# Block attention residual with LayerNorm: the scale and the shift applied in PSUM (VectorE multiply, TensorE accumulate, ScalarE copy) in place of two VectorE passes over SBUF

## Chip, cores and metric

One core of one Trainium2 chip. The metric is the device time of one execution in microseconds (us).

## What is computed

x is 4 x 1024 x 1024 fp32, four batches b of 1024 positions with 1024 channels (H); Wk and Wo are 1024 x 1024. For each batch:

```
blocks = sums of x over 8 blocks of 128 positions         # 8 x 1024
keys   = blocks @ Wk.T, divided by their rms, times rms_weight
attn   = softmax(keys @ cond[1])                          # 8 numbers
P      = (attn @ blocks) @ Wo.T                           # one row of 1024, the same for all positions
y      = x + P
out    = x + (y - mean(y)) / sqrt(var(y) + 1e-6) * gamma + beta
```

The last line is, per position p with r = 1/sqrt(var + 1e-6) and m = -mean: out = x * (1 + r gamma) + (r (P gamma) + r m gamma + beta). The factor of x and the term added are each a sum of few products (a number of the position) x (a row over the channels), so TensorE makes both as matmuls of small rank: A = 1 + r gamma, and C = the rest, and out = x * A + C.

## The kernel before

The work is cut into 32 tiles of 128 positions x 1024 channels, t = 8 b + j, eight tiles for each batch. All of x lies in SBUF (X); the kernel works in place and stores from there. Wk and Wo are loaded into the places of batches 2 and 3, transposed by TensorE and copied to WkT and WoT (first 45 us or so); then x of batches 2 and 3 is loaded there.

For each batch there is a chain that ends with the row P. On TensorE: `sums` (block sums, L666), `sums_t`, `keys`, `values` (L694), `rows`, `attn_col`, `p_rows` (L729), `c_rows`. On ScalarE: `r_copy`, `kk_sum` (square sum of the keys, L353), `key_rms` (logarithm and exponential, L358 and L360), `softmax_exp` (L364), `v_copy`, `p_copy` (P to SBUF as Pb, L369), `neg_mu`. On VectorE: `rt_copy`, `score` (L508), `row_a`, `row_b`, `row_c` (ten operations on 1 x 8 numbers in SBUF, L521 to L551), `col_a`, `col_b`, `rc_copy` (the rows of C to ROWS, L584).

For each tile: GpSimd adds Pb to x into one of two buffers x2 (`add_p`, L277); ScalarE squares that with a sum (`square`, L383) and sums rows of x of a later tile (`rowsum`, L335); after each group of four tiles ScalarE makes a first 1/sqrt (`first_rstd`) and GpSimd refines it and splits it into bf16 parts (`stats`, ten small operations, L288 to L311). TensorE turns these into LT (`stat_rows`, copied by VectorE in `lt_copy`, L590), and makes A(t) into psA and C(t) into psC: each two matmuls of 96 rows and 512 columns (`outer`, L763). VectorE does `mult` (X = X * psA, L594) and `add` (X = X + psC, L599), and SyncE stores pairs of tiles as they are done.

The rows of C of one batch lie in ROWS at partitions 0 to 31 or 64 to 95, by turns (C_AT), the rows of A at 32 to 63. LT holds zeros in the block that is not meant, so all 96 rows can be contracted.

psA and psC have one buffer each (two banks). A(t) waits until `mult(t-1)` has read psA, C(t) until `add(t-1)` has read psC.

The order on each engine is written out by hand. The loop over t is the frame, and two places, 2t and 2t+1, lie in each turn of it; `chain_steps(place)` puts a step of batch c there by START[c] plus the numbers in TE (TensorE) and VE (VectorE). On ScalarE the numbers R_AT, KK_AT, RMS_AT, EXP_AT and P_AT say at which t a step of batch c stands. An engine works through its list strictly in order, so a step waits for all that stands ahead of it. Batch 2's keys stand at t = 2 to 4 on TensorE, its square sum at t = 10 on ScalarE, its row steps at t = 5 and 6 on VectorE, p_rows(2) at t = 8, p_copy(2) at t = 14 on ScalarE. For batch 3: keys at t = 10 to 12, square sum at t = 18, row steps at t = 13 and 14, softmax_exp(3) at t = 20, p_rows(3) at t = 16, p_copy(3) at t = 22. The row sums end with t = 21.

## Time and profile before

| | |
|---|---|
| time of three runs | 190.57, 190.65 and 190.91 us, median 190.65 |
| profiled execution | span 189.1 us; its own time is not listed beside it |
| TensorE busy | 153.2 us (81%) |
| VectorE busy | 125.8 us (67%) |
| ScalarE busy | 101.1 us (53%) |
| GpSimd busy | 96.0 us (51%) |
| mean granted TensorE clock | 0.777 |
| HBM | 25.18 MB read, 16.78 MB written |

The span runs from the first to the last instruction of the profiled execution. The granted clock is 1.0 at 2.4 GHz and 0.5 at 1.2 GHz. A row of a timeline gives the start and the length in us, the line, the operation, what it writes and reads, and how often; PE is TensorE's matmuls, PEld its weight loads, DVE VectorE, ACT ScalarE, POOL GpSimd. What stands in square brackets is idle time before it and who ended it. Matmuls are pipelined: two that follow each other overlap in the records.

### The profile page before, as it was taken

How to read it: one execution, taken by the hardware profiler on the slowest of the kernel's cores; microseconds unless marked ns; L12 is line 12 of the kernel's file. 1: busy time of each engine (PE TensorE's matmuls, PEld its weight loads, DVE VectorE, ACT ScalarE, POOL GpSimd, SP SyncE). 2: the span in 40 equal slices, each digit the busy share in tenths (PEclk: the TensorE clock that was granted, in tenths of full speed). 3: DMA queues.
4: the chain of work that ended last, by engine and by line, in shares of the span. 5: the costliest groups of instructions: out<-in, count | busy, mean ns of one | idle time of the engine just before them, and what ended most of it. 6: DMA issues, size and time to landing. Idle time of an engine off the chain costs nothing.

```text
span 189.1 us, 3361 instructions
## 1 busy us (share of the span) xinstructions
PE 153.2 (81%) x1249; PEld 65.6 (35%) x1249; DVE 125.8 (67%) x199; ACT 101.1 (53%) x209; POOL 96.0 (51%) x134
## 2 busy tenths in 40 slices
PE   3998999999597698898918989992697969877860
PEld 1223989884254134343302435330141201102100
DVE  0312744762105754969998299999939999997982
ACT  2183962549792677996910696980946262530000
POOL 7100000002976885798970079978228998940000
PEclk9999999999999965799985558999555555555555
DMA  5999999999999700324105052350405325555456
GB/s 167 400 414 414 411 407 410 406 406 409 406 409 406 283 0 0 138 89 185 40 0 222 0 205 97 147 225 0 186 36 221 159 85 212 211 225 222 191 211 264
DMA packets 10831, 42.17 MB, mean 223 GB/s; under 512 B 552, under 2 KB 576, under 8 KB 10816
## 3 DMA queue, kind: packets, MB, share of 16 engines
q1 hardware_dynamic: 10816, 41.96, 55.9%
q8 instruction: 10, 0.16, 0.4%
q14 instruction: 5, 0.04, 0.1%
HBM read 25.18 MB, written 16.78 MB: 222 GB/s over the span
## 4 chain that ended last, share of the span: by engine, by line
PE 31%; DVE 19%; POOL 19%; DMA 11%; issue 7%; ACT 7%; SPq 4%; POOLq 0%; ACTq 0%; DVEq 0%
POOL x L277 15%; DMA X<-in_L_cond_Wo_dram 11%; PE psB L694 8%; PE psC L763 7%; DVE X L599 6%; PE psA L763 3%; PE psB L729 3%; SPq L222 3%; ACT x L383 3%; DVE ROWS L533 3%; PE psA L784 2%; DVE X L594 2%; PE psC L784 2%; PE psB L675 2%; DVE ROWS L535 1%
## 5 line engine op out<-in xcount | busy, mean ns | idle before, releaser
L277 POOL TENSOR_TENSOR x<-X,Pb 128x1024 f32<-128x1024 f32 x32 | 75.0, 2367 | 62.5 <-ACT Pb L369 56.8
L599 DVE TENSOR_TENSOR X<-X,psC 128x1024 f32<-128x1024 f32 x32 | 39.0, 1219 | 12.9 <-PE psC L763 11.9
L383 ACT ACTIVATE x<-x,negmu 128x1024 f32<-128x1024 f32 x32 | 36.6, 1143 | 16.5 <-POOL x L277 16.2
L763 PE MATMUL psC<-ROWS,LT 96*128 96x512 bf16 x64 | 29.3, 555 | 17.5 <-DVE X L599 17.5
L594 DVE TENSOR_TENSOR X<-X,psA 128x1024 f32<-128x1024 f32 x32 | 38.9, 1216 | 4.1 <-PE psA L763 3.9
L335 ACT ACTIVATE rowjunk<-X 128x1024 bf16<-128x1024 f32 x32 | 33.6, 1050 | 7.8 <-DMA X<-in_x_dram 7.5
L763 PE MATMUL psA<-ROWS,LT 96*128 96x512 bf16 x64 | 28.2, 536 | 3.5 <-DVE LT L590 2.1
L675 PE MATMUL psB<-X,ones 128*32 128x512 f32 x128 | 18.2, 684 | 0.0
L763 PEld LDWEIGHTS psC<-ROWS,LT 96*128 96x128 bf16 x64 | 5.0, 114 | 36.4 <-issue 36.0
L694 PE MATMUL psB<-WkT,rT 128*32 128x256 f32 (+1 forms) x320 | 17.5, 356 | 0.0
L694 PE MATMUL psB<-WoT,rT 128*32 128x256 f32 (+1 forms) x320 | 16.3, 339 | 0.0
L763 PEld LDWEIGHTS psA<-ROWS,LT 96*128 96x128 bf16 x64 | 4.9, 109 | 23.6 <-issue 18.2
L694 PEld LDWEIGHTS psB<-WkT,rT 128*32 128x32 f32 x320 | 9.8, 114 | 5.5 <-issue 2.7
L694 PEld LDWEIGHTS psB<-WoT,rT 128*32 128x32 f32 x320 | 9.5, 109 | 4.7 <-issue 2.7
L795 PE MATMUL psC<-ROWS 96*128 96x512 bf16 x22 | 8.1, 539 | 2.9 <-POOL ROWS L246 2.9
L784 PE MATMUL psA<-identF,X 128*128 128x128 f32 x64 | 8.5, 276 | 0.5 <-DVE WoT L607 0.2
L364 ACT ACTIVATE ROWS<-ROWS 1x8 f32<-1x8 f32 x4 | 0.8, 205 | 14.5 <-DVE ROWS L542 14.5
L784 PE MATMUL psC<-identF,X 128*128 128x128 f32 x64 | 8.3, 272 | 0.0
L607 DVE COPY WoT<-psC 128x512 f32<-128x512 f32 x8 | 5.2, 686 | 4.1 <-PE psC L784 4.0
L607 DVE COPY WkT<-psC 128x512 f32<-128x512 f32 x8 | 5.2, 686 | 3.7 <-PE psC L784 3.7
L504 DVE COPY rT<-psB 128x128 f32<-128x128 f32 x8 | 1.9, 284 | 8.5 <-PE psB L685 8.5
L729 PE MATMUL psB<-Pb,attn 32*128 32x256 f32 x24 | 7.3, 708 | 0.3
(117 smaller groups left out, 166.3 us busy)
## 6 DMA issues: line engine op xcount, KB each, us to landing
X<-in_x_dram SPq DMA_DIRECT2D x8, 2048.0 KB, 23.2
out_dram<-X SPq DMA_DIRECT2D x15, 1024.0 KB, 4.0
X<-in_L_cond_Wk_dram SPq DMA_DIRECT2D x4, 1024.0 KB, 16.6
X<-in_L_cond_Wo_dram SPq DMA_DIRECT2D x4, 1024.0 KB, 20.1
out_dram<-X SPq DMA_DIRECT2D x2, 512.0 KB, 2.8
x<-in_L_cond_ln_gamma_dram SPq DMA_DIRECT2D x1, 4.0 KB
x<-in_L_cond_ln_beta_dram SPq DMA_DIRECT2D x1, 4.0 KB
x<-in_cond_dram SPq DMA_DIRECT2D x1, 4.0 KB
```

The source lines that it names most:

```text
L277: pool.tensor_tensor(x2[:, t % 2, :], X[:, t * H:(t + 1) * H], Pb[:, (t // NT % 2) * H:(t // NT % 2 + 1) * H], ALU.add).then_inc(x2_done, 1)
L335: act.activation(rowjunk[:, :], x_tile(b, j), ACT.Copy, scale=-1.0 / H, accum_out=negx[:, bass.ds(b * NT + j, 1)]).then_inc(rowsum_done, 1)
L383: act.activation(x2[:, j % 2, :], x2[:, j % 2, :], ACT.Square, bias=negmu[:, bass.ds(b * NT + j, 1)], accum_out=sqs[:, bass.ds(b * NT + j, ...
L594: dve.tensor_tensor(x_tile(b, j), x_tile(b, j), psA[:, :], ALU.mult).then_inc(mult_done, 1)
L599: dve.tensor_tensor(x_tile(b, j), x_tile(b, j), psC[:, :], ALU.add).then_inc(final_done, 1)
L607: dve.tensor_copy(WT[:, 4 * h:4 * h + 4, k * P:(k + 1) * P], psC[:, h * HALF:(h + 1) * HALF].rearrange("p (c k) -> p c k", c=4)).then_inc( ...
L675: last = mm(psB[32 * q:32 * q + 32, 0:HALF], ones[:, 3 - i:35 - i], X[:, at:at + HALF], start=(i == 0), stop=(i == NT // 2 - 1))
L694: last = mm(psB[32 * q:32 * q + 32, at + lo:at + lo + n], rT[:, c, :], WT[:, c, k:k + n], start=(c == 0), stop=(c == HC - 1))
L729: mm((psB if b else psA)[:, q * QK:(q + 1) * QK], attn[32 * q:32 * q + 32, :], Pb[32 * q:32 * q + 32, at:at + QK], start=True, stop=True). ...
L763: last = mm(ps[:, f * HALF:(f + 1) * HALF], LT[:, j // G, (j % G) * P:(j % G + 1) * P], ROWS[0:K3, at + f * HALF:at + (f + 1) * HALF], sta ...
L784: last = nc.tensor.transpose(ps[:, c * P:(c + 1) * P], X[:, at:at + P], identF[:, :])
L795: mm(psC[:, 0:HALF], ROWS[0:K3, 0:P], ROWS[0:K3, 0:HALF], start=True, stop=True)
```

## The change

- psA and psC become two slots, taken by turns by whole tiles: tile t has slot t mod 2 for A and for C.
- A(t) is written with a start flag and without a stop; it waits for `final_done` of tile t-2. VectorE's `mult` writes its product back into the slot. C(t) waits for `mult_done` of its own tile and is accumulated onto the product.
- ScalarE's new `evacuate(t)` copies the slot to X and sets `final_done`. In ScalarE's list the copy of tile t-7 stands right behind the square of tile t (LAG = 7), the last seven behind the loop. VectorE's `add` is gone.
- A and C contract 32 rows each (partitions 32 to 63 for A, 0 to 31 or 64 to 95 for C) where they contracted 96.
- TensorE's order within a turn becomes C(t-1), A(t), statistics, chain steps (C(0) between the two places of t = 1), where it was A(t), statistics, chain steps with C(t-1) between the two places.
- `rc_copy` of batches 2 and 3 waits for the C tiles up to the last but one batch, and C waits for `rc_ready` at the first tile of a batch.

```diff
--- before.py
+++ after.py
@@ -184,6 +184,8 @@
 
 
         START = {1: -10, 2: 4, 3: 20}
+        LAG = 7
+        slots = (psA, psC)
         TE = dict(sums_t=-1, keys=1, values=6, rows=8, sums=8, attn=11, p_rows=12, c_rows=17)
         VE = dict(rt_copy=-1, score=6, row_a=7, row_b=8, row_c=9, col_a=10, col_b=15, rc_copy=18)
         R_AT = {1: 0, 2: 4, 3: 13}
@@ -422,11 +424,17 @@
             neg_mu(0)
             rowsum(1, 2)
             summed = NT + 3
+            def evacuate(t):
+                act.wait_ge(c_ready, t + 1)
+                act.activation(x_tile(0, t), slots[t % 2][:, :], ACT.Copy).then_inc(final_done, 1)
+
             for t in range(B * NT):
                 b, j = divmod(t, NT)
                 if t and j == 0:
                     neg_mu(b)
                 square(b, j)
+                if t >= LAG:
+                    evacuate(t - LAG)
                 if j % G == G - 1:
                     first_rstd(b, j // G)
                 for c in range(1, B):
@@ -445,6 +453,8 @@
                     if summed < B * NT:
                         rowsum(*divmod(summed, NT))
                         summed += 1
+            for t in range(B * NT - LAG, B * NT):
+                evacuate(t)
 
 
         @block.vector
@@ -576,10 +586,10 @@
                                      ppp[:, :, :].rearrange("p j c -> p c j").unsqueeze(2)
                                      .broadcast_to([P, HC, 3, 3])))
 
-            def rc_copy(b, t=None):
+            def rc_copy(b):
                 dve.wait_ge(rc_psum, b + 1)
-                if t is not None:
-                    dve.wait_ge(c_ready, t)
+                if b >= 2:
+                    dve.wait_ge(c_ready, (b - 1) * NT)
                 c = C_AT[b % 2]
                 dve.tensor_copy(ROWS[c:c + KR, H:2 * H], ps7[c:c + KR, :]).then_inc(rc_ready, 1)
 
@@ -591,12 +601,8 @@
 
             def mult(b, j):
                 dve.wait_ge(a_ready, b * NT + j + 1)
-                dve.tensor_tensor(x_tile(b, j), x_tile(b, j), psA[:, :], ALU.mult).then_inc(mult_done, 1)
-
-            def add(b, j):
-                dve.wait_ge(c_ready, b * NT + j + 1)
-                dve.wait_ge(mult_done, b * NT + j + 1)
-                dve.tensor_tensor(x_tile(b, j), x_tile(b, j), psC[:, :], ALU.add).then_inc(final_done, 1)
+                ps = slots[(b * NT + j) % 2]
+                dve.tensor_tensor(ps[:, :], x_tile(b, j), ps[:, :], ALU.mult).then_inc(mult_done, 1)
 
             def w_copy(m):
 
@@ -642,7 +648,7 @@
                     if k == VE["col_b"]:
                         col_b(c)
                     if k == VE["rc_copy"]:
-                        rc_copy(c, place // 2)
+                        rc_copy(c)
 
             for place in range(START[1], 0):
                 chain_steps(place)
@@ -653,10 +659,7 @@
                 if t % G == G - 1 and t + 1 < B * NT:
                     lt_copy(*divmod((t + 1) // G, NG))
                 chain_steps(2 * t)
-                if t:
-                    add(*divmod(t - 1, NT))
                 chain_steps(2 * t + 1)
-            add(B - 1, NT - 1)
 
 
         @block.tensor
@@ -754,21 +757,26 @@
                 last = mm(ps6[lo:lo + KR, 0:G * P // 2], ROWS[0:KR, 0:KR], ROWS[0:KR, 0:G * P // 2], start=True, stop=True)
                 last.then_inc(lt_psum, 1)
 
-            def outer(b, j, ps, at, ready, freed):
-                t = b * NT + j
-                pe.wait_ge(lt_ready, NG * b + j // G + 1)
-                if t:
-                    pe.wait_ge(freed, t)
+            def outer(t, lo, at, first, ready):
+                j = t % NT
                 for f in range(2):
-                    last = mm(ps[:, f * HALF:(f + 1) * HALF], LT[:, j // G, (j % G) * P:(j % G + 1) * P],
-                              ROWS[0:K3, at + f * HALF:at + (f + 1) * HALF], start=True, stop=True)
+                    last = mm(slots[t % 2][:, f * HALF:(f + 1) * HALF],
+                              LT[lo:lo + KR, j // G, (j % G) * P:(j % G + 1) * P],
+                              ROWS[lo:lo + KR, at + f * HALF:at + (f + 1) * HALF], start=first, stop=not first,
+                              skip_group_check=True)
                 last.then_inc(ready, 1)
 
-            def a_tile(b, j):
-                outer(b, j, psA, 0, a_ready, mult_done)
-
-            def c_tile(b, j):
-                outer(b, j, psC, H, c_ready, final_done)
+            def a_tile(t):
+                pe.wait_ge(lt_ready, t // G + 1)
+                if t >= 2:
+                    pe.wait_ge(final_done, t - 1)
+                outer(t, KR, 0, True, a_ready)
+
+            def c_tile(t):
+                if t % NT == 0:
+                    pe.wait_ge(rc_ready, t // NT + 1)
+                pe.wait_ge(mult_done, t + 1)
+                outer(t, C_AT[t // NT % 2], H, False, c_ready)
 
             def w_block(m):
                 stage, landed = (2, wk_landed) if m < HC else (3, wo_landed)
@@ -873,15 +881,16 @@
             for place in range(START[1] + TE["attn"], 0):
                 chain_steps(place)
             for t in range(B * NT):
-                b, j = divmod(t, NT)
-                a_tile(b, j)
+                if t >= 2:
+                    c_tile(t - 1)
+                a_tile(t)
                 if t % G == G - 1 and t + 1 < B * NT:
                     stat_rows(*divmod((t + 1) // G, NG))
                 chain_steps(2 * t)
-                if t:
-                    c_tile(*divmod(t - 1, NT))
+                if t == 1:
+                    c_tile(0)
                 chain_steps(2 * t + 1)
-            c_tile(B - 1, NT - 1)
+            c_tile(B * NT - 1)
 
 
 # ---- launch: one core; inputs and outputs as the reference has them ----
```

## Rows read from the trace of the kernel before

**Rows 1.** Page, parts 1 and 2: busy time; granted clock in 40 slices
```profile
PE 153.2 (81%) x1249; PEld 65.6 (35%) x1249; DVE 125.8 (67%) x199; ACT 101.1 (53%) x209; POOL 96.0 (51%) x134
...
PEclk9999999999999965799985558999555555555555
```

**Rows 2.** Waits of the whole span: us in total, times, longest us
```profile
POOL x L277 <- ACT Pb L369: 56.8, 4, 40.2
...
ACT ROWS L364 <- DVE ROWS L542: 14.5, 4, 5.8
```

**Rows 3.** Windows, one stretch: length, busy time of the five engines
```profile
74.07:140.49 66.42, 54.43 (x441) 21.16 (x440) 55.02 (x79) 43.51 (x95) 44.92 (x56) 0.78 0.28 112
```

**Rows 4.** Timeline of TensorE, last tiles (start us, us, line)
```profile
177.58 1.01 PE L763 MATMUL psA<-ROWS,LT 96*128 96x512 bf16 x2
...
180.00 1.01 PE L763 MATMUL psA<-ROWS,LT 96*128 96x512 bf16 x2
```

**Rows 5.** Timeline of VectorE: the score's multiply, and the last tiles
```profile
57.80 0.43 DVE L508 SCALAR_TENSOR_TENSOR psB<-psB,vv 128x256 f32<-128x256 f32 x1 [5.50 <-ACT Pb L353]
...
178.64 1.22 DVE L594 TENSOR_TENSOR X<-X,psA 128x1024 f32<-128x1024 f32 x1
...
184.75 1.22 DVE L599 TENSOR_TENSOR X<-X,psC 128x1024 f32<-128x1024 f32 x1 [1.20 <-PE psC L763]
```

**Rows 6.** Groups by line: busy us, mean ns of one, idle time before
```profile
L594 DVE TENSOR_TENSOR X<-X,psA 128x1024 f32<-128x1024 f32 x32 | 38.9, 1216 | 4.1 <-PE psA L763 3.9
L383 ACT ACTIVATE x<-x,negmu 128x1024 f32<-128x1024 f32 x32 | 36.6, 1143 | 16.5 <-POOL x L277 16.2
L335 ACT ACTIVATE rowjunk<-X 128x1024 bf16<-128x1024 f32 x32 | 33.6, 1050 | 7.8 <-DMA X<-in_x_dram 7.5
...
L369 ACT ACTIVATE Pb<-psB 128x1024 f32<-128x1024 f32 x3 | 3.1, 1024 | 5.1 <-PE ps L733 5.1
```

**Rows 7.** Timeline of ScalarE: squares and the steps of the chain
```profile
74.07 1.14 ACT L383 ACTIVATE x<-x,negmu 128x1024 f32<-128x1024 f32 x1
...
84.68 0.36 ACT L353 ACTIVATE Pb<-psB 128x256 f32<-128x256 f32 x1
...
107.95 1.02 ACT L369 ACTIVATE Pb<-psB 128x1024 f32<-128x1024 f32 x1 [1.50 <-PE ps L733]
...
121.03 0.38 ACT L353 ACTIVATE Pb<-psB 128x256 f32<-128x256 f32 x1 [0.40 <-PE psB L694]
...
132.68 0.20 ACT L364 ACTIVATE ROWS<-ROWS 1x8 f32<-1x8 f32 x1 [5.80 <-DVE ROWS L542]
...
140.49 1.02 ACT L369 ACTIVATE Pb<-psB 128x1024 f32<-128x1024 f32 x1 [2.63 <-PE ps L733]
...
161.37 1.15 ACT L383 ACTIVATE x<-x,negmu 128x1024 f32<-128x1024 f32 x1 [3.93 <-POOL x L277]
```

**Rows 8.** Timeline of TensorE: tiles 2 and 8, p_rows(2), transposes
```profile
74.16 1.06 PE L763 MATMUL psA<-ROWS,LT 96*128 96x512 bf16 x2
...
103.40 1.03 PE L763 MATMUL psA<-ROWS,LT 96*128 96x512 bf16 x2
104.37 2.54 PE L729 MATMUL psB<-Pb,attn 32*128 32x256 f32 x8
...
110.93 1.06 PE L685 MATMUL psB<-identF,RB 128*128 128x128 f32 x4
```

**Rows 9.** Timeline of VectorE: row steps, last copy of LT
```profile
90.92 0.16 DVE L530 SCALAR_TENSOR_TENSOR ROWS<-ROWS 1x8 f32<-1x8 f32 x1
91.12 2.27 DVE L533 TENSOR_TENSOR ROWS<-ROWS 1x8 f32<-1x8 f32 x1
...
127.25 2.19 DVE L530 SCALAR_TENSOR_TENSOR ROWS<-ROWS 1x8 f32<-1x8 f32 x1
...
171.70 0.42 DVE L590 COPY LT<-ps 96x512 bf16<-96x512 bf16 x1 [0.84 <-PE ps L754]
```

**Rows 10.** Timeline of GpSimd: its adds beside batch 2's row steps
```profile
90.99 7.00 POOL L277 TENSOR_TENSOR x<-X,Pb 128x1024 f32<-128x1024 f32 x3
```

## The prediction, made before the result was known

> **What bounds the kernel now.** I read the page first: no engine is full. TensorE is busy 81% of the 189.1 us, VectorE 67%, ScalarE 53%, GpSimd 51% [rows 1]; so waits decide, not a sum of work. The list of waits says which: GpSimd stands 56.8 us before adds that need a batch's projection row Pb, and ScalarE 14.5 us before the exponential that needs VectorE's row steps [rows 2]. That is one chain per batch: keys, their square sum, the score, some ten tiny row steps, softmax, Pb (p_copy), then GpSimd's eight adds, squares, statistics, and the tiles. Its steps are written into the tile loops of TensorE, VectorE and ScalarE at fixed places, so whatever delays tile t delays the step beside it. From square(7) at 74.07 to batch 3's p_copy at 140.49, ScalarE is busy 43.51 of 66.42 us and VectorE 55.02 [rows 3]. At the very end the loop is the limit: a tile takes 2.42 us (A, multiply, C, add interleaved), the last add ends at 185.97, the span 3.1 us later [rows 4, 5].
>
> **Prices.** The multiply now writes PSUM instead of SBUF. No 1024-column row of that form exists; L508 reads PSUM and SBUF and writes PSUM, 256 columns in 0.43 us; L594 takes 1.216 us for 1024 [rows 5, 6]. Bounds: 1.216 if the place of the result is free, and 0.43 + 768 x 1.19 ns (L594's time per column, its fixed part in it) = 1.34. A gain I exclude, since the same columns are read. I take 1.22, the value of the nearest shape. The 32 adds (39 us of VectorE) go. The copy on ScalarE is the form of L369, PSUM to SBUF, 1.024 us, and needs no accumulator read; 32 of them are 33 us. Between a square (1.14 us) and a row sum (1.05) [rows 6] it costs 1.0 to 1.02. The matmuls keep 512 columns and their number; only the rows of the array change. I take no gain for one alone.
>
> **Two places where the order counts.** First, tile t shares its PSUM slot with t-2, so A(t) waits for copy(t-2), and that copy stands in ScalarE's queue behind square(t+5). In the trace A(2) starts at 74.16 and square(7) at 74.07 [rows 7, 8]. TensorE runs just abreast of the square it will now have to follow. Behind A(t) on TensorE's queue are keys, values, rows and p_rows of the next batch; VectorE's row steps stand behind the multiply that waits for A(t); behind the copy on ScalarE stand the square sum, logarithm, exponential and p_copy. A lag of 7 means a deadline of 5 tiles, and there is no such slack.
> Second, TensorE's order is C(t-1), A(t), C(t), and C(t) waits for multiply(t), which needs A(t). So one tile is now a serial loop: A, multiply, C.
>
> **The sum up to the last Pb.** Copy 0 follows square(7): it runs 75.2 to 76.2, so A(2) starts at 76.3 (before 74.16). ScalarE then carries 1.14 + 1.0 + 1.05 = 3.2 us a tile, where 2.2 was enough. Going on so, with neg_mu 0.55 and the extra row sum of t = 8, A(3) follows copy 1 at 80.5, and batch 2's square sum runs at 87.9 instead of 84.68 [rows 7]: +3.2. Its row steps begin near 94.2. Three of them (L533, L535, L538) took 2.3 us each before while GpSimd ran three adds in a row, against 0.16 for L530, the same kind of step clear of the adds [rows 9, 10]. GpSimd's next three adds move as well (their statistics wait for the logarithm behind copy 4), so I expect the same collision, from about 94.8 to 101.8, not less. The exponential then comes at about 102, attn_col at 102.3, then sums, C(7), A(8) and p_rows as before, p_copy(2) at 110.2 (before 107.95) [rows 7]: only +2.3, since ScalarE's 3 to 4 us of waiting ahead of the exponential absorb two copies. From there copies 8 to 11 come before the square sum of batch 3: 125.5 (before 121.03), +4.5. Copies 12 and 13 come before its logarithm: 132.9. Row steps from 133.3 meet two GpSimd adds (before: two, L530 and L533) and end at 138.0; exponential 138.05 (before 132.68), +5.4. Then square(21) and copy 14 must pass before A(16), which stands before p_rows(3): p_copy(3) at 146.6 instead of 140.49, **+6.1 us**. A check of the same sum from the other side: 16 copies of 1.02 add 16.3 us to ScalarE in this stretch, which had 22.9 idle; of these, about 10 are found again and 12 to 13 stay as waits.
>
> **The sum after it.** The granted clock is 0.5 (1.2 GHz) from 132 us to the end [rows 1]; the new loop leaves TensorE more idle than the old, which stayed at 0.5 while 84% busy in its last tiles, so I keep 1.2 GHz. A from start to multiply is 1.06 us (177.58 to 178.64) [rows 4, 5], the multiply 1.22, the hop to C 0.14 (the multiply's end at 179.86 to the next matmul at 180.00), then C's first half 0.43 before A(t+1) can begin, if A(t+1) runs beside C's second half: 2.83 us. If it must wait for both halves, 3.25. What speaks for the overlap: A uses array rows 32 to 63 and C others, and they write different banks. In p_rows (L729, 32-row blocks) 8 matmul records of 256 columns end within 2.54 us; four transposes of 128 fp32 columns take 1.06 us, so 0.24 per 128 columns and 0.47 per 256; eight in series would need 8 x 0.47 = 3.8 us [rows 8]. So different row blocks do overlap here; I take 2.83.
> Squares of batch 3 follow GpSimd, which follows Pb: square(29) moves from 161.37 to 167.5 [rows 7], copy 22 ends at 169.7 behind it, and A(24) waits for that. (A(17) at 147.2 plus 7 x 2.83 would be 167.0: the copy's place in the queue costs 2.7 us.) Seven tiles on, A(31) starts at 189.5; C(31) 2.40 later, 191.9, ends 192.9; copy 31 ends 194.0; the last store and the rest take 3.1 as before: span 197.1. LT for the last four tiles, copied at 171.70 before [rows 9], comes at about 178.7, before A(28) at 181.0, so statistics are not the limit. Stores are covered: one pair per 5.7 us.
> The execution's own time is not listed beside its span; the median 190.65 is 1.55 above 189.1. Forecast: 197.1 + 1.6 = **198.7 us**.
>
> **What costs nothing.** rc_copy's new constant waits (C tiles of the batch before last) are long met at its place; C's wait for rc_ready too, since rc_copy stands many tiles ahead; if that cover went, each would cost 0.7 us. The stores now wait for ScalarE instead of VectorE; SP does nothing else by then.
> The change also makes TensorE pass between 32-row blocks and whole-array shapes twice a tile. The trace has such a passage around p_rows: it begins at 104.37, 0.06 before A(8)'s records end, and the transposes and the A and C tiles that follow keep their usual 1.0 us a pair [rows 8]. I price it at nothing.
> The Trainium skill speaks against that ("TensorEngine Tiling (Array Packing)", Key Properties): changing the tiling mode drains TensorE. By it each passage would cost about what a matmul pair needs beyond its columns, 1.01 - 2 x 0.43 = 0.15 us (an estimate); two a tile, in the twelve or so tiles where TensorE has other work, make up to 3.6 us of TensorE time, of which ScalarE's slower pace hides most, so some 1 us more, 199.7. The trace's missing gap speaks against it.
>
> **Rivals.**
> No overlap: A(t+1) waits for all of C. A(24) at 170.0, A(31) at 192.8, span 200.4, **202.0 us**. For it: A and C matmuls are bf16 and write whole banks, not the form of p_rows.
> Full clock in the tail: TensorE at 2.4 GHz gives 0.62 + 1.22 + 0.14 + 0.22 = 2.2 us a tile; then copies and LT decide: A(28) at 178.8, A(31) 185.4, end of copy 189.1, span 192.2, **193.8 us**. Against it: the 0.5 shown for the last 57 us.
> Low clock earlier: TensorE's new waits could keep 0.5 in 76 to 98 and 116 to 132, where it stood near 1.0 before (0.7 to 0.9 in the slices of the page, 9 being full) [rows 1]. A block of keys or values, some 1.0 us there, doubles, a tile there goes from 3.2 to 3.7 us of TensorE work, some 12 tiles: +6, **205 us**.
> Faster: VectorE no longer carries adds, and ScalarE's slower pace spaces GpSimd's adds. If the row steps of batches 2 and 3 fall into gaps, five blocked steps (about 2.1 us over their 0.16 each, of which ScalarE's own queue gives back half) vanish: p_copy(3) at 141.5, near the old 140.49. With the fast tail too, 193.8 - 5.1 = **188.7 us**. It decides only if p_copy(3) comes before about 143 and the clock is full at the end; against it, one more us of ScalarE per tile stands whatever VectorE does.
> No effect: the lost and saved waits cancel, **190.6**; the same two conditions, half met.
>
> **Numbers.** Forecast 0.45 (its own range 195.5 to 201.5, from +4 to +8 us at the last Pb and a multiply of up to 1.34); no overlap 0.20; fast tail 0.12; low clock earlier 0.10; faster 0.09; same 0.04. A difference under 0.2% (0.4 us) can't be told from none. Range 192.0 to 206.0 leaves out the two last and a little above. Slower 0.87, same 0.04, faster 0.09.
>
> **What would show it.** A(2) near 76.3 and A(t) following copy(t-2) by a hop: the first step. p_copy(3) near 146.6: the first sum; if it stands near 141 the deadlines cost nothing. In the tail, starts of A 2.83 apart (3.25: no overlap; 2.2: full clock), the wait of A(24) on ScalarE. Row steps of 2.3 us in batches 2 and 3: the collision. The forecast is wrong if VectorE's list of steps, freed of adds, reaches the exponentials several us sooner than 102 and 138.

## The result

| | before | after |
|---|---|---|
| time, median of 4 runs | 190.61 us (190.40 to 190.91) | 192.84 us (192.03 to 193.79) |
| ratio | 1 | 1.0134, 95% interval 1.0068 to 1.0201 |
| span of the profiled execution (its time) | 189.1 us | 190.2 us (192.03) |
| VectorE / ScalarE / TensorE / GpSimd busy | 125.8 / 101.1 / 153.2 / 96.0 us | 92.2 / 130.0 / 142.4 / 95.7 us |

The change makes the kernel slower by 1.3%, as forecast in sign, but 2.2 us and not 8. The same kernel run again on another chip, between the experiments, gave 1.0201 (1.0152 to 1.0251). The profiled execution is the fastest of the four. In some executions a kernel takes over 1.5% longer than in its fastest one, at a lower granted clock; the ratios leave those out, the medians do not.

Parts 1 and 2 of the page after, beside [rows 1]:

```profile
PE 142.4 (75%) x1249; PEld 67.4 (35%) x1249; DVE 92.2 (48%) x167; ACT 130.0 (68%) x241; POOL 95.7 (50%) x134
...
PEclk9999999999889965559997558879555555555555
```

VectorE has lost 34 us of work and ScalarE has 29 more; these sums alone don't say what the change costs, for no engine is full.

ScalarE's timeline after (start us, us, line), beside [rows 7]. L371 is p_copy, L429 a copy out of a slot, L355 the square sum of the keys, L366 an exponential, L385 a square:

```profile
70.83 1.02 ACT L371 ACTIVATE Pb<-psB 128x1024 f32<-128x1024 f32 x1 [0.28 <-PE ps L736]
...
74.02 1.01 ACT L429 ACTIVATE X<-psA 128x1024 f32<-128x1024 f32 x1
...
86.81 0.38 ACT L355 ACTIVATE Pb<-psB 128x256 f32<-128x256 f32 x1
...
98.56 0.20 ACT L366 ACTIVATE ROWS<-ROWS 1x8 f32<-1x8 f32 x1
...
106.73 1.02 ACT L371 ACTIVATE Pb<-psB 128x1024 f32<-128x1024 f32 x1 [0.48 <-PE ps L736]
...
121.68 0.37 ACT L355 ACTIVATE Pb<-psB 128x256 f32<-128x256 f32 x1
...
134.08 0.20 ACT L366 ACTIVATE ROWS<-ROWS 1x8 f32<-1x8 f32 x1 [4.89 <-DVE ROWS L552]
...
141.82 1.02 ACT L371 ACTIVATE Pb<-psB 128x1024 f32<-128x1024 f32 x1 [0.74 <-PE ps L736]
...
163.03 1.15 ACT L385 ACTIVATE x<-x,negmu 128x1024 f32<-128x1024 f32 x1 [3.16 <-POOL x L279]
...
164.18 1.00 ACT L429 ACTIVATE X<-psA 128x1024 f32<-128x1024 f32 x1
```

The square sums, exponentials and p_copies of batches 2 and 3 can be read against those of before: 86.81 (84.68), 98.56 (98.56), 106.73 (107.95), 121.68 (121.03), 134.08 (132.68), 141.82 (140.49). But p_copy of batch 1 stands at 70.83 here and at 72.02 in the trace of before, ahead of any work of the new kind on ScalarE. Executions of one and the same code differ there: 70.6 to 72.7 us in the variants below that share all instructions up to it. (More of it under "The start", below.) So I compare two intervals. **From p_copy(1) to p_copy(3)**: 68.5 us before, 71.0 after, 72.4 in the second profile of the changed kernel; forecast 74.6. **From p_copy(3) to the end of the last tile's work**: 45.5 before (185.97 - 140.49), 45.3 after (187.13 - 141.82); forecast 47.4.

VectorE's timeline after, beside [rows 5, 9]. L548, L552, L561, L540 and L543 are row steps on 1 x 8 or 1 x 32 numbers, L600 the copy of LT, L605 the multiply:

```profile
93.06 0.16 DVE L540 SCALAR_TENSOR_TENSOR ROWS<-ROWS 1x8 f32<-1x8 f32 x1
...
93.71 2.29 DVE L548 TENSOR_TENSOR ROWS<-ROWS 1x8 f32<-1x8 f32 x1
...
96.23 2.10 DVE L552 TENSOR_SCALAR ROWS<-ROWS 1x8 f32<-1x8 f32 x1
...
99.09 1.55 DVE L561 TENSOR_SCALAR ROWS<-ROWS 1x32 f32<-1x32 f32 x1
...
129.22 1.62 DVE L540 SCALAR_TENSOR_TENSOR ROWS<-ROWS 1x8 f32<-1x8 f32 x1 [0.73 <-ACT ROWS L362]
130.88 2.26 DVE L543 TENSOR_TENSOR ROWS<-ROWS 1x8 f32<-1x8 f32 x1
...
174.92 0.41 DVE L600 COPY LT<-ps 96x512 bf16<-96x512 bf16 x1
...
181.33 1.23 DVE L605 TENSOR_TENSOR psA<-X,psA 128x1024 f32<-128x1024 f32 x1 [1.20 <-PE psA L763]
183.76 1.23 DVE L605 TENSOR_TENSOR psC<-X,psC 128x1024 f32<-128x1024 f32 x1 [1.20 <-PE psC L763]
```

GpSimd's three adds beside batch 2's row steps, after, beside [rows 10]:

```profile
93.61 6.98 POOL L279 TENSOR_TENSOR x<-X,Pb 128x1024 f32<-128x1024 f32 x3
```

TensorE's timeline after, beside [rows 4, 8]. Where two matmuls of one tile stand as x1 each, those of another stand between them:

```profile
75.17 1.01 PE L763 MATMUL psA<-ROWS,LT 32*128 32x512 bf16 x2 [1.03 <-ACT X L429]
...
148.15 1.01 PE L763 MATMUL psC<-ROWS,LT 32*128 32x512 bf16 x2
149.09 0.61 PE L754 MATMUL ps<-identB,SM 128*32 128x128 bf16 x8
...
165.32 1.00 PE L763 MATMUL psA<-ROWS,LT 32*128 32x512 bf16 x2 [1.73 <-ACT X L429]
...
182.61 0.60 PE L763 MATMUL psA<-ROWS,LT 32*128 32x512 bf16 x1 [1.32 <-DVE psA L605]
182.71 0.58 PE L763 MATMUL psC<-ROWS,LT 32*128 32x512 bf16 x1
183.01 0.63 PE L763 MATMUL psA<-ROWS,LT 32*128 32x512 bf16 x1
183.09 0.63 PE L763 MATMUL psC<-ROWS,LT 32*128 32x512 bf16 x1
185.04 1.03 PE L763 MATMUL psC<-ROWS,LT 32*128 32x512 bf16 x2 [1.32 <-DVE psC L605]
```

Reader's guide to it. A(2) starts at 75.17, ended by ScalarE's copy 0: the new deadline. A(24) starts at 165.32 after 1.73 us of waiting for copy 22, which stands behind square(29) at 163.03. In the last tiles the order is C of one tile, A of the next, C, A (at 182.61, in psA, it is C(30), which waits for multiply(30); at 182.71, in psC, A(31)). The starts are 0.10, 0.30 and 0.08 us apart: the two pairs run beside each other almost completely. From multiply to multiply (181.33 to 183.76) is 2.43 us.

### The profile page after: what moved, and what is told of

It reads as the page before. It is cut to its first block, busy times and chain, and to the rows that moved or that the text cites. A ratio compares the mean times of both kernels' runs of the same rounds, so it can differ in the third digit from the quotient of the medians.

```text
span 190.2 us, 3300 instructions
## 1 busy us (share of the span) xinstructions
PE 142.4 (75%) x1249; PEld 67.4 (35%) x1249; DVE 92.2 (48%) x167; ACT 130.0 (68%) x241; POOL 95.7 (50%) x134
## 4 chain that ended last, share of the span: by engine, by line
PE 30%; ACT 26%; DVE 13%; POOL 11%; DMA 10%; issue 5%; SPq 4%; ACTq 0%; POOLq 0%
DMA X<-in_L_cond_Wo_dram 10%; PE psB L697 9%; ACT x L385 9%; POOL x L279 7%; ACT X L429 7%; ACT rowjunk L337 5%; PE psA L763 4%; PE psC L763 4%; PE psB L732 3%; DVE psA L605 3%; DVE psC L605 3%; SPq L224 3%; PE psA L792 2%; ACT Pb L371 2%; PE ps L736 2%
## 5 line engine op out<-in xcount | busy, mean ns | idle before, releaser
L385 ACT ACTIVATE x<-x,negmu 128x1024 f32<-128x1024 f32 x32 | 36.5, 1142 | 8.5 <-POOL x L279 8.3
L763 PE MATMUL psA<-ROWS,LT 32*128 32x512 bf16 x64 | 28.8, 544 | 17.3 <-DVE psA L605 8.7
L763 PE MATMUL psC<-ROWS,LT 32*128 32x512 bf16 x64 | 28.6, 542 | 9.6 <-DVE psC L605 8.5
L605 DVE TENSOR_TENSOR psA<-X,psA 128x1024 f32<-128x1024 f32 x16 | 19.7, 1229 | 22.8 <-PE psA L763 22.7
L605 DVE TENSOR_TENSOR psC<-X,psC 128x1024 f32<-128x1024 f32 x16 | 19.6, 1228 | 19.1 <-PE psC L763 19.0
L697 PE MATMUL psB<-WkT,rT 128*32 128x256 f32 (+1 forms) x320 | 21.1, 407 | 0.0
L429 ACT ACTIVATE X<-psC 128x1024 f32<-128x1024 f32 x16 | 16.1, 1009 | 5.5 <-PE psC L763 5.5
L429 ACT ACTIVATE X<-psA 128x1024 f32<-128x1024 f32 x16 | 16.2, 1010 | 4.5 <-PE psA L763 4.5
L763 PEld LDWEIGHTS psA<-ROWS,LT 32*128 32x128 bf16 x64 | 4.0, 99 | 34.2 <-issue 16.7
L697 PEld LDWEIGHTS psB<-WkT,rT 128*32 128x32 f32 x320 | 12.1, 126 | 5.7 <-issue 2.8
L763 PEld LDWEIGHTS psC<-ROWS,LT 32*128 32x128 bf16 x64 | 4.0, 99 | 21.9 <-DVE psC L605 15.6
```

The lines of the kernel that those rows point to most:

```text
L385: act.activation(x2[:, j % 2, :], x2[:, j % 2, :], ACT.Square, bias=negmu[:, bass.ds(b * NT + j, 1)], accum_out=sqs[:, bass.ds(b * NT + j, ...
L429: act.activation(x_tile(0, t), slots[t % 2][:, :], ACT.Copy).then_inc(final_done, 1)
L605: dve.tensor_tensor(ps[:, :], x_tile(b, j), ps[:, :], ALU.mult).then_inc(mult_done, 1)
L697: last = mm(psB[32 * q:32 * q + 32, at + lo:at + lo + n], rT[:, c, :], WT[:, c, k:k + n], start=(c == 0), stop=(c == HC - 1))
L763: last = mm(slots[t % 2][:, f * HALF:(f + 1) * HALF], LT[lo:lo + KR, j // G, (j % G) * P:(j % G + 1) * P], ROWS[lo:lo + KR, at + f * HALF: ...
```

## Experiments

Each ratio is to the kernel before, run on the same chip; "gated" is explained at the fourth. Where I quote an interval or a wait, it is of the profiled execution.

### Is the tail's short tile due to the 32-row blocks?

```diff
-                              LT[lo:lo + KR, j // G, (j % G) * P:(j % G + 1) * P],
-                              ROWS[lo:lo + KR, at + f * HALF:at + (f + 1) * HALF], start=first, stop=not first,
+                              LT[:, j // G, (j % G) * P:(j % G + 1) * P],
+                              ROWS[0:K3, at + f * HALF:at + (f + 1) * HALF], start=first, stop=not first,
...
-                if t % NT == 0:
-                    pe.wait_ge(rc_ready, t // NT + 1)
+                pe.wait_ge(rc_ready, 1 + (t >= 4) + (t >= 11) + (t >= 19))
...
-                if b >= 2:
-                    dve.wait_ge(c_ready, (b - 1) * NT)
+                if b >= 1:
+                    dve.wait_ge(c_ready, (0, 4, 11, 19)[b])
```

> The changed kernel with 96-row blocks as before (the waits on ROWS go back too). Theory: in the tail of the changed kernel a tile takes 2.43 us because A(t+1) begins 0.1 us after C(t) and runs beside it; with 96 rows it must follow both halves of C. Then a tile takes 1.06 + 1.23 + 0.13 + 0.83 = 3.25 us, the 7 tiles after A(24) alone cost 5.7 us more, tiles 17 to 23 some more: 198 to 201 us. Rival: 32 rows save nothing because matmuls of 512 columns cost the same, and the tile's 2.43 comes from something else: 192 to 194 us, tile period unchanged.

Measured: 203.96 us, ratio 1.0641 (1.0501 to 1.0780). TensorE's timeline of it, near the end:

```profile
188.29 1.01 PE L763 MATMUL psA<-ROWS,LT 96*128 96x512 bf16 x2 [1.41 <-DVE psA L605]
189.09 1.06 PE L763 MATMUL psC<-ROWS,LT 96*128 96x512 bf16 x2
191.57 1.01 PE L763 MATMUL psC<-ROWS,LT 96*128 96x512 bf16 x2 [1.41 <-DVE psC L605]
```

Here A of the next tile starts 0.80 after C of the last (188.29 to 189.09), and the next C 3.28 us after the last (188.29 to 191.57). From p_copy(3) (148.21) to the end of the last copy is 52 us, where the changed kernel has 45.3. The theory's mechanism holds, and its 198 to 201 us was too low: the stretch from p_copy(1) (72.80) to p_copy(3) is longer too, 75.4 us against 71.0. The 32-row blocks are what keeps the serial tile at 2.43 us; the slot scheme with 96 rows costs 6%.

### Does the second slot repay something at the start?

```diff
                 pe.wait_ge(lt_ready, t // G + 1)
+                if t == 1:
+                    pe.wait_ge(mult_done, 1)
```

> The changed kernel, but A(1) waits for multiply(0) as it had to with one buffer. Theory: the second slot lets A(1) start 1.0 us earlier, which moves p_rows(1) and p_copy(1) (70.83 against 72.02 before) and so repays part of the copies' cost. Then p_copy(1) comes at about 71.9 and the end 0.5 to 1.1 us later, 193 to 194 us. Rival: the start of batch 1 is absorbed by later waits, and the time stays within 0.3 us of the changed kernel.

Measured: 193.34 us, 1.0148 (1.0039 to 1.0257). ScalarE's timeline, first and last p_copy:

```profile
70.85 1.02 ACT L371 ACTIVATE Pb<-psB 128x1024 f32<-128x1024 f32 x1
...
143.11 1.02 ACT L371 ACTIVATE Pb<-psB 128x1024 f32<-128x1024 f32 x1 [0.74 <-PE ps L736]
```

p_copy(1) stands at 70.85 with the wait and 70.83 without. These two alone prove little, but p_rows(1) starts 2.45 us after A(0) in both (65.31 to 67.76 with the wait, 64.99 to 67.44 without): A(1) does not set it. The theory that the second slot brings the earlier p_copy(1) falls.

### The place of the copy in ScalarE's list

First the copy behind the first 1/sqrt instead of ahead of it:

```diff
-                if t >= LAG:
-                    evacuate(t - LAG)
                 if j % G == G - 1:
                     first_rstd(b, j // G)
+                if t >= LAG:
+                    evacuate(t - LAG)
```

> The changed kernel with the copy behind the first 1/sqrt of a group instead of ahead of it. Theory: the copy ahead of it delays the statistics of each group by 1.0 us, the last group's too, and that is on the path to the last four tiles: LT for them at 173.9 instead of 174.92, time 1.0 us lower, 191 to 192. Rival: the copy chain, not the statistics, sets the tail (A(24) waits for copy 22): no change within 0.3 us.

Measured: 192.42 us, 1.0115 (1.0068 to 1.0161): not to be told from the changed kernel. The last LT came at 175.48, with p_copy(3) at 142.56, so 32.9 us after it against 33.1 in the changed kernel; the whole microsecond expected isn't there.

Then a lag of 6 and the copy behind the chain steps (with a lag of 7 there, copy 4 would stand behind the logarithm that waits, through A(6), for copy 4: a deadlock; by the same reading the lag of 7 is the least with the copy ahead of them, for the exponential at t = 13 stands in such a ring; neither was run):

```diff
-        LAG = 7
+        LAG = 6
...
-                if t >= LAG:
-                    evacuate(t - LAG)
...
+                if t >= LAG:
+                    evacuate(t - LAG)
                 for _ in range(0 if t in NO_SUM else 2 if t in TWO_SUMS else 1):
```

> The changed kernel with copies one tile earlier in ScalarE's list (lag 6) and behind the chain steps of their turn instead of ahead. Theory: the place of the copies is what costs: A(t) now follows square(t+4), A(2) starts near 72 instead of 75.17, the square sum of batch 2 comes 1 to 3 us earlier, A(24) no longer waits for square(29); time 188 to 191 us. Rival: ScalarE's load counts and not the place: then the exponentials and the last p_copy stand where they stood, 192 to 194 us, or ScalarE waits for C tiles and it is slower still.

Measured: 193.38 us, 1.0156 (1.0104 to 1.0209), the batch's Pb no earlier (p_copy(1) to p_copy(3) 73.0 us), as the rival had it. By this run alone the place costs nothing; the same edit in the gated kernel, below, says otherwise.

### Held row steps: GpSimd's adds gated

VectorE's row steps take 0.16 us, and 1.5 to 2.3 us where GpSimd runs an add of 2.36 us at the same time; each ends as the add ends. The Trainium skill ("SBUF — State Buffer", Who interferes with whom) says that a VectorE instruction with two SBUF inputs contends with a GpSimd instruction that reads SBUF; the trace agrees, L543 and L548 with 2.3 us, and L552, whose second input is one number from SBUF, is held as well, 2.10 us. The gate lets adds 14 and 22 start only when row_c of their batch is done:

```diff
+                if t in (14, 22):
+                    pool.wait_ge(row_step, ROW_STEPS * (2 if t == 14 else 3) + 10)
                 add_p(t)
```

> The changed kernel, but GpSimd's add 14 waits for the end of batch 2's row steps and add 22 for the end of batch 3's. Theory: VectorE's row steps are held by GpSimd's adds (2.3 us each), and how many are held decides a good part of the time up to the last Pb; with the gate one is held per batch where two and three were, exponential of batch 3 2 us earlier, row_c of batch 2 1.5 us earlier; time 2 to 3.5 us below the changed kernel. Rival: ScalarE's queue with the copies sets the exponentials (that of batch 2 found no wait in the changed kernel), and nothing is gained, within 0.5 us.

In the changed kernel: 190.89 us, 1.0051 (0.9995 to 1.0106), against 1.0201 of the changed kernel on the same chip: 2.5 us gained, as the theory had it. In one thing the rival was right: batch 2's exponential comes no earlier, 28.5 us after p_copy(1) against 28.2. ScalarE's own list, with the copies in it, sets it. What is gained lies behind it: 1.3 us up to p_copy(2) (9.15 to 7.84) and 1.8 from there to batch 3's exponential (27.4 to 25.6).

> The kernel before with the same gate. Theory: here ScalarE has room and waits 3.9 and 5.8 us for the row steps; two held steps of batch 2 and one of batch 3 vanish, exponential of batch 2 3 us earlier (95.5 against 98.56), of batch 3 2 us more; time 3 to 5 us below the kernel before, 185.5 to 187.5. Rival: the later adds cost as much, no gain.

In the kernel before: **181.00 us, 0.9523 (0.9476 to 0.9570)**. Far more than either theory said. ScalarE's timeline (L371 p_copy, L366 exponential), then VectorE's held steps in it:

```profile
71.64 1.02 ACT L371 ACTIVATE Pb<-psB 128x1024 f32<-128x1024 f32 x1 [0.88 <-PE ps L735]
...
94.27 0.20 ACT L366 ACTIVATE ROWS<-ROWS 1x8 f32<-1x8 f32 x1
...
100.16 1.02 ACT L371 ACTIVATE Pb<-psB 128x1024 f32<-128x1024 f32 x1
...
123.01 0.20 ACT L366 ACTIVATE ROWS<-ROWS 1x8 f32<-1x8 f32 x1 [3.70 <-DVE ROWS L544]
...
130.82 1.02 ACT L371 ACTIVATE Pb<-psB 128x1024 f32<-128x1024 f32 x1 [2.46 <-PE ps L735]
```

```profile
90.73 2.27 DVE L535 TENSOR_TENSOR ROWS<-ROWS 1x8 f32<-1x8 f32 x1
...
119.68 2.19 DVE L532 SCALAR_TENSOR_TENSOR ROWS<-ROWS 1x8 f32<-1x8 f32 x1
```

In batches 2 and 3 one step is held instead of three and two. The exponential of batch 2 comes at 94.27 instead of 98.56, but p_copy(2) 7.8 us earlier (100.16 against 107.95): from exponential to p_copy now takes 5.9 us instead of 9.4. What else changed there shows in the window from 98 to 112 us (length, busy time of PE, PEld, DVE, ACT, POOL, then the granted clock), first of this kernel, then of the kernel before:

```profile
98.00:112.00 14.00, 12.91 (x96) 6.20 (x97) 11.43 (x19) 12.37 (x25) 11.92 (x16) 0.76 0.43 173
```

```profile
98.00:112.00 14.00, 11.49 (x37) 4.55 (x38) 9.37 (x15) 7.55 (x17) 2.48 (x2) 0.50 0.26 102
```

The part of it at the low clock in this kernel, and the whole low stretch in the kernel before:

```profile
102.00:108.00 6.00, 6.00 (x34) 3.20 (x33) 5.72 (x12) 5.65 (x14) 4.93 (x12) 0.50 0.45 178
```

```profile
98.00:115.00 17.00, 14.49 (x56) 6.12 (x60) 12.19 (x24) 10.49 (x23) 4.79 (x12) 0.50 0.31 124
```

TensorE stood idle for 4.62 us before C(6) in the kernel before, waiting through VectorE's `add` for the row steps, and its clock was 0.50 in the 17 us from 98 to 115. Now it waits 0.39 us before C(6) (at 95.25), the clock stays at 1.00 until about 101.7 and is 0.50 for some 6 us only. So in these two traces the held steps cost twice, once as a wait and once by the clock.

A stricter gate (adds 13 and 21 wait for row_b too):

```diff
+                if t in (13, 14, 21, 22):
+                    pool.wait_ge(row_step, ROW_STEPS * (2 if t < 16 else 3) + (8 if t % 8 == 5 else 10))
                 add_p(t)
```

> The kernel before with a stricter gate: adds 13 and 21 wait for row_b, 14 and 22 for row_c. The one held step of 2.3 us per batch goes too, but add 13 and add 21 start 1 to 3 us later, and square 13 stands ahead of batch 2's exponential. Theory: a gain of 0.5 to 2 us over the simple gate (181.0): 179 to 180.5. Rival: the later square takes it all back: 181 to 182.

Measured: **178.76 us, 0.9435 (0.9396 to 0.9474)**, faster than both kernels by over 5%, and a little below the theory's range. Of the held steps of batches 2 and 3 one of 0.99 us is left.

### What the copies cost, with and without the collisions

The changed kernel with half copies (512 columns; the right half of each output tile is left out):

```diff
-                act.activation(x_tile(0, t), slots[t % 2][:, :], ACT.Copy).then_inc(final_done, 1)
+                act.activation(x_tile(0, t, 0, HALF), slots[t % 2][:, 0:HALF], ACT.Copy).then_inc(final_done, 1)
```

> The changed kernel with copies of 512 columns instead of 1024; the other half of the output is left out. Theory: the copies' load on ScalarE delays batch 3's Pb by what they take; 16 copies cost 7 us less there, of which waits for row steps take back most: last p_copy 1.5 to 3 us earlier, and 0.4 us of the end: time 2 to 3.5 us below the changed kernel. Rival: ScalarE has room for whole copies and only the serial tile and the row steps bound it: only the 0.4 us of the last copy and the copy that A(24) waits for, so 0.4 to 1 us.

Measured: 190.26 us (186.82 to 190.49), ratio 0.9895 (0.9809 to 0.9981), where the changed kernel on the same chip has 193.34 and 1.0201: 3.1 us by the medians, 5.8 by the ratios, which rest on two of the six runs here. The size is loose, but the load does cost.

The same, gated:

> The changed kernel with the gate on adds 14 and 22 and copies of 512 columns (half of the output is left out). Theory: with the collisions gone, the copies' time on ScalarE is what holds the chain; half of it off gives half of the 10 us between the changed kernel and the kernel before, both gated (190.9 and 181.0): 184 to 187 us. Rival: the place of the copies (A waits for the copy two tiles back) costs and not their length: 188.5 to 190.5 us.

Measured: 185.06 us, 0.9682 (0.9610 to 0.9753): half of the copies' time is worth 3.7% here, more than half of the 5.5% between 1.0051 and 0.9523.

Lag 6 and the late place, gated:

> The changed kernel with the gate, and copies at lag 6 behind the chain steps. Theory: ScalarE's load is the cost; the place moves little, 189.5 to 192 us. Rival: the deadline of A(t) is the cost: a tile more of slack gives 3 us or more, 188 us or less.

Measured: 187.04 us, 0.9868 (0.9824 to 0.9913), 1.8% less than the gated changed kernel. The expectation set a bound of 188 for the rival, and it came true: with the collisions gone the place of the copies costs some 3.5 us, beside the load. The edit changes two things at once, the deadline of A(t) and what the chain steps have ahead of them in ScalarE's list; which of them counts was not tried.

The load alone. The kernel before, gated, with a copy of 1024 columns behind each square from t = 7 on, into a scratch row, for which nobody waits but ScalarE itself (its row sums write the same row, so they wait for it too):

```diff
+            def extra(rows):
+                act.wait_ge(rowsum_done, rows)
+                if extras[0]:
+                    act.wait_ge(extra_done, extras[0])
+                act.activation(rowjunk[:, :], WoT[:, 0, :], ACT.Copy).then_inc(extra_done, 1)
+                extras[0] += 1
...
                 square(b, j)
+                if t >= 7:
+                    extra(summed)
```

> The kernel before with the gate, and in ScalarE's list, right behind each square from t = 7 on, a copy of 1024 columns that nobody waits for (into a scratch row; VectorE's adds stay). It has the load of the change on ScalarE without its waits. Theory: load costs most of the 10 us: 186 to 190 us. Rival: ScalarE had room (it waits 8.4 us for row steps in all, 16 for squares), the cost is in the new waits: 181 to 183.5 us.

Measured: 190.96 us, 1.0056 (1.0023 to 1.0089). Against 0.9523 that is 5.6%, as much as the whole difference between the two gated kernels (1.0051 to 0.9523). The place of the copies costs 1.8% of its own in the gated changed kernel, so by these ratios something else in the change gives about as much back; VectorE's missing adds are the candidate, and that was not tried. First and last p_copy are 68.9 us apart where the gated kernel without the load has 59.2 (this profiled execution took 193.04 us, 2.1 above the median, so part of the 9.7 may be its own):

```profile
72.63 1.02 ACT L375 ACTIVATE Pb<-psB 128x1024 f32<-128x1024 f32 x1 [1.26 <-PE ps L748]
...
141.53 1.02 ACT L375 ACTIVATE Pb<-psB 128x1024 f32<-128x1024 f32 x1 [0.54 <-PE ps L748]
```

The same load in the kernel before without the gate:

> The kernel before without the gate, with the same 25 copies on ScalarE that nobody waits for. Theory: the kernel before waits 14.5 us for held row steps on ScalarE, and the load fits into those waits: +1 to +4 us over the kernel before, far less than the 10 us that it costs with the gate. Rival: the load costs its 10 us here too, and the changed kernel is only 2 us slower because its overlap of A and C and its second slot pay the rest back: 198 us or more where the kernel before gives 190.

Measured: 195.26 us, 1.0319 (1.0265 to 1.0372): 3.2% where the gated kernel pays 5.6. It lies between the two expectations. It is also more than the whole change costs (1.0134 and 1.0201): here too the rest of the change gives 1 to 2% back, as the rival had it, and which part of it does was not tried. ScalarE's timeline (p_copy(1), exponential and p_copy of batches 2 and 3), and VectorE's held steps in it:

```profile
70.59 1.01 ACT L373 ACTIVATE Pb<-psB 128x1024 f32<-128x1024 f32 x1
...
98.10 0.20 ACT L368 ACTIVATE ROWS<-ROWS 1x8 f32<-1x8 f32 x1
...
143.19 1.02 ACT L373 ACTIVATE Pb<-psB 128x1024 f32<-128x1024 f32 x1 [0.53 <-PE ps L746]
```

```profile
98.62 1.88 DVE L564 TENSOR_SCALAR ROWS<-ROWS 1x32 f32<-1x32 f32 x1
...
130.58 1.55 DVE L543 SCALAR_TENSOR_TENSOR ROWS<-ROWS 1x8 f32<-1x8 f32 x1 [3.84 <-ACT ROWS L364]
132.17 2.26 DVE L546 TENSOR_TENSOR ROWS<-ROWS 1x8 f32<-1x8 f32 x1
```

The load puts off ScalarE's squares, and with them the statistics that stand ahead of GpSimd's next adds. These start at 93.48, when all of row_b is done (its last step ends at 93.0), where before the first add starts with row_b's first step [rows 9, 10]. Only one step of batch 2 is held, 1.88 us, and it stands behind the exponential, where the kernel before has three of 2.3 ahead of it. p_copy(1) to p_copy(3) takes 72.6 us, 4.1 more than before.

### The 32-row blocks alone

The kernel before, gated, with A and C on 32 rows each, psA, psC and the adds as before:

```diff
-                    last = mm(ps[:, f * HALF:(f + 1) * HALF], LT[:, j // G, (j % G) * P:(j % G + 1) * P],
-                              ROWS[0:K3, at + f * HALF:at + (f + 1) * HALF], start=True, stop=True)
+                    last = mm(ps[:, f * HALF:(f + 1) * HALF], LT[lo:lo + KR, j // G, (j % G) * P:(j % G + 1) * P],
+                              ROWS[lo:lo + KR, at + f * HALF:at + (f + 1) * HALF], start=True, stop=True)
```

> The kernel before with the gate and only the 32-row blocks of the change. Theory: A and C can overlap on TensorE, but each has one buffer and VectorE's two passes (2.42 us a tile) set the tail, so no gain there and little before: 180 to 181.3 us against 181.0. Rival: the overlap also frees TensorE in the stretches at the low clock: 1 us or more below 181.0.

Measured: 185.70 us (182.19 to 188.19), 0.9808 (0.9746 to 0.9871), and scattered: one run at 182.19 (granted clock 0.788), five at 185.16 to 188.19 (0.740 to 0.765), where the gated kernel with 96 rows has 179.51 to 181.28 (0.793 to 0.810). Both expectations miss: no gain is seen. That the 32-row blocks cost anything here is not shown either: the best run is 1.2 us above the other kernel's median, on another chip, and what the five longer runs show can't be told from their lower clock (by the best run alone the ratio would be 0.96).

## Why the prediction was right and wrong

**Right.** The sign, and what brings it: A(2) near 76.3 (measured 75.17), waiting for copy 0; A(24) waiting for copy 22 behind square(29); the multiply at 1.23 us (1.22 taken) and the copy at 1.01; the clock at 0.5 in the tail. Counted from p_copy(1), A(2) stands where it was forecast (4.34 us after it, 4.3 forecast). The load of the copies costs in the stretch up to batch 3's Pb: alone it makes 4.1 us there, in the changed kernel there are 2.5 and 3.9 us in its two profiles.

**The collision.** The step that failed is "I expect the same collision, from about 94.8 to 101.8, not less", in the sum up to the last Pb. The adds did what was forecast: counted from p_copy(1), their 7 us stand at the same place (93.61 to 100.59 measured; 94.8 to 101.8 less the 1.2 us of p_copy(1)). The row steps did not. Row_b began 0.55 us before the first add (93.06 and 93.61), where before it began together with it (90.92 and 90.99), so three steps slipped through in front; one was held by the first add (2.29 us) and one by the second (2.10), and the third add held a step of row_c (1.55), behind the exponential. The forecast's own times, 94.2 and 94.8, leave room for those three steps of 0.2 us; I carried the old collision along as a block instead. From p_copy(1) to batch 2's exponential I took 30.0 us; it is 27.7, and the exponential found its input ready, 0.2 us before ScalarE was done with its copy. Fewer held steps would not have brought it earlier (28.5 with the gate). That is 2.3 of the 3.6 us by which the stretch p_copy(1) to p_copy(3) came out shorter (71.0 against 74.6). Another 0.5 lie between p_copy(2) and batch 3's exponential, and 0.8 between that and its p_copy (7.7 against 8.5). In the second profile of the changed kernel the same two steps are held, the exponential comes after 28.2 us and the whole stretch is 72.4, so of the 3.6 us some 1.4 can go with the execution. In the rival called faster I had named that ScalarE's slower pace moves GpSimd's adds off the row steps. They are not spaced, as it says (three adds in 6.98 us), but they come later against the row steps; that was too small to carry the sign, but it was at work.

**The tile.** "C's first half 0.43 before A(t+1) can begin": it begins after 0.10; and the hop from multiply to C is 0.05 and not 0.14 (182.56 to 182.61). (The terms I wrote add up to 2.85, not 2.83.) A tile is 2.43 us, and the tail 45.3 instead of 47.4: 2.4 us less over the seven tiles from A(24) to A(31), 0.4 more ahead of them, 0.1 less behind. I had taken the matmuls of one row block to go first as a pair; TensorE lets C and A alternate, half by half. With 96 rows the tile is 3.28, as in the rival "no overlap" (3.25), whose 202 us is near the 204 of that kernel. The Trainium skill ("TensorE: Matmul & The Clock Gate", Part 3, Packing small matmuls) puts the starts of such matmuls 4 ns apart; here it is 0.08 to 0.10 us at 1.2 GHz.

**The start.** 1.2 us of the 6.9 between the forecast span (197.1) and the measured one (190.2) are p_copy(1) at 70.83. 3.6 + 2.1 + 1.2 = 6.9. p_copy(1) goes above all with the moment at which the granted clock falls around p_rows(1). The stretch from 66 to 72 us in two variants of the kernel before that share all instructions up to p_copy(1), first the load without the gate, then the stricter gate (last but two: granted clock):

```profile
66.00:72.00 6.00, 4.22 (x28) 1.78 (x21) 3.79 (x5) 5.20 (x10) 4.43 (x3) 1.00 0.00 0
```

```profile
66.00:72.00 6.00, 5.91 (x22) 2.04 (x15) 2.60 (x4) 3.90 (x7) 4.21 (x2) 0.50 0.00 0
```

At 1.00 p_rows(1) takes 1.50 us and p_copy(1) comes 5.46 us after A(0); at 0.50 it comes 7.55 after. The changed kernel's second profile keeps the full clock there too (0.99) and has the same 5.46: at that clock the change moves nothing. Of the 1.2 us between the profiles of before and after, 0.5 lie ahead of A(0) and 0.7 behind it (6.54 and 5.84), with the clock at 0.61 and 0.64. Of the 0.7 a part can be the change's own, for p_rows(1) starts 2.96 us after A(0) before and 2.45 after; how much is open.

**What the price hid.** Gated, the change costs 9.9 us (190.89 against 181.00). That the forecast of 8 us for the kernels without the gate lies nearer to this is chance: it was summed with the collision in it. The kernel before lost 9 us to held row steps and the low clock behind them. Two delays of one chain don't add: the second is paid partly out of the first one's waits: the load alone costs 5.6% with the gate and 3.2% without.

**The drain** at a change of tiling mode, which the Trainium skill names ("TensorEngine Tiling (Array Packing)", Key Properties) and which I weighed at 1 us. My reading that the trace has no gap went by the ends of records, which overlap. By the starts there is one, at 1.2 GHz in the kernel before: the whole-array transposes follow a pair after 0.80 us and another pair after 0.81 to 0.85, but p_rows follows after 0.97 [rows 8] and stat_rows after 0.95:

```profile
110.13 1.01 PE L763 MATMUL psC<-ROWS,LT 96*128 96x512 bf16 x2 [0.55 <-DVE X L599]
...
158.38 1.01 PE L763 MATMUL psA<-ROWS,LT 96*128 96x512 bf16 x2
159.33 0.61 PE L751 MATMUL ps<-identB,SM 128*32 128x128 bf16 x8
```

That is some 0.13 us a passage, near the 0.15 that I estimated. But the kernel before has such passages as well, and behind a pair of 32 rows stat_rows starts after 0.94 (148.15 to 149.09): the change made this one no dearer. What the passages cost that the change added, no run separates.

Open: why the granted clock falls earlier in some executions than in others around p_rows(1); which part of the change pays back what its copies' load costs beyond it; why the changed kernel's runs scatter (192.0 to 193.8, spans 190.2 to 192.1) where those of before on that chip stay within 0.5; on the other chips the kernel before scatters too (188.0 to 192.9).

## What to carry to other kernels

Before pricing new work on an engine's queue, look for waits in the same chain that will absorb it, and ask what makes them: here tiny VectorE steps on SBUF numbers, held for 2.3 us each by GpSimd's long adds. They were worth more (5%) than the change: order the long instructions around the short chain with one semaphore. A serial loop of matmul, multiply, matmul is bearable when the two matmuls use different 32-row blocks and different banks, for they then overlap almost fully (with 96 rows in different banks they do not; 32-row blocks in one bank were not tried); and a copy at lag n, with two slots, is a deadline n - 2 tiles away.

## What was not expected of the hardware

Matmuls of two row blocks alternate (C, A, C, A), with starts 0.10, 0.30 and 0.08 us apart at 1.2 GHz. A gate of two waits on GpSimd took 9.3 us off the kernel before. From p_copy(1) on, 3.9 of them lie ahead of batch 2's exponential and 1.9 ahead of batch 3's, but 3.5 between batch 2's exponential and its p_copy, where the granted clock is 1.00 instead of 0.50 and p_rows takes 1.47 us instead of 2.54 [rows 8]. A 1 x 8 VectorE operation with one tensor and one number from SBUF was held by a GpSimd add as long as one with two tensors (2.10 and 2.29 us).
